# Row one-hot of an adjacency build made by ScalarE (Abs, then Relu) instead of by a VectorE compare, in a graph-network kernel

## The edit

VectorE's compare for the row one-hot is gone. The keys of a band are now kept as `128 j - key` (negated, with the band's offset added) for the row; ScalarE makes `Abs(column + that)`, the distance from the key, into `off_row` (two buffers), and then `Relu(1 - distance)` into `row_hot`, which is one where the distance is zero and zero elsewhere. It does so up to two steps (`AHEAD`) ahead of the eviction at which it stands, within one chunk. TensorE waits for both one-hots of a step. The one-hot buffers are four instead of five. Band 0 has its negated keys in `first_rows`; a band's keys are waited for with `near_kept` one higher, since `first_rows` counts too. Two semaphores of the setup are merged into others.

```diff
-HOT_BUFS = 5
+HOT_BUFS = 4
+AHEAD = 2
...
+        first_rows = plane_part(band_tiles[0])
+        off_row = plane_part(2 * P // 2).bitcast(BF16).rearrange("p (u r) -> p u r", u=2)
...
                     pe.wait_ge(build_hot, t + 1)
+                    pe.wait_ge(row_hot_made, t + 1)
...
             if j > 3:
                 dve.wait_ge(build_hot, first_step[j - 2])
-            dve.tensor_copy(near_keys[:, j % 3, :, 0:band_tiles[j]],
-                            keys[:, :, bass.ds(start, band_tiles[j])]).then_inc(near_kept, 1)
+                dve.wait_ge(row_hot_made, first_step[j - 2])
+            dve.tensor_scalar(near_keys[:, j % 3, 0, 0:band_tiles[j]], keys[:, 0, bass.ds(start, band_tiles[j])], -1.0,
+                              float(P * j), ALU.mult, ALU.add)
+            dve.tensor_copy(near_keys[:, j % 3, 1, 0:band_tiles[j]],
+                            keys[:, 1, bass.ds(start, band_tiles[j])]).then_inc(near_kept, 1)
...
                         if j > 0:
-                            dve.wait_ge(near_kept, j)
+                            dve.wait_ge(near_kept, j + 1)
                     if t >= HOT_BUFS:
                         dve.wait_ge(build_used, t - HOT_BUFS + 1)
-                    of = near_keys[:, j % 3, :, n] if j else keys[:, :, n]
-                    dve.tensor_scalar(row_hot[:, t % HOT_BUFS, :], column_iota[:, 0:P], float(P * j), of[:, 0:1],
-                                      ALU.add, ALU.is_equal)
-                    dve.tensor_scalar(column_hot[:, t % HOT_BUFS, :], column_iota[:, :], of[:, 1:2], None,
+                    of = near_keys[:, j % 3, 1, n:n + 1] if j else keys[:, 1, n:n + 1]
+                    dve.tensor_scalar(column_hot[:, t % HOT_BUFS, :], column_iota[:, :], of, None,
                                       ALU.is_equal).then_inc(build_hot, 1)
...
-            for j in bands_built(turn_end[c], turn_end[c + 1]):
+            def off_rows(t):
+                j, n = steps[t]
+                act.wait_ge(near_kept, j + 1)
+                if t >= 2:
+                    act.wait_ge(row_hot_made, t - 1)
+                bias = near_keys[:, j % 3, 0, n:n + 1] if j else first_rows[:, n:n + 1]
+                act.activation(off_row[:, t % 2, :], column_iota[:, 0:P], ACT.Abs, bias=bias).then_inc(off_row_made, 1)
+
+            def rows(t):
+                act.wait_ge(off_row_made, t + 1)
+                if t >= HOT_BUFS:
+                    act.wait_ge(build_used, t - HOT_BUFS + 1)
+                act.activation(row_hot[:, t % HOT_BUFS, :], off_row[:, t % 2, :], ACT.Relu, bias=ones[:, 0:1],
+                               scale=-1.0).then_inc(row_hot_made, 1)
+
+            here = [first_step[j] + n for i in range(turn_end[c], turn_end[c + 1]) for g in range(TURN_GROUPS)
+                    for j, n in build_at.get((i, g), ())]
+            for t in here[:1]:
+                off_rows(t)
+            for t in here[:AHEAD]:
+                if t < here[-1]:
+                    off_rows(t + 1)
+                rows(t)
+            for t in here:
+                if t + AHEAD <= here[-1]:
+                    if t + AHEAD < here[-1]:
+                        off_rows(t + AHEAD + 1)
+                    rows(t + AHEAD)
+                j, n = steps[t]
+                if n < band_tiles[j] - 1:
+                    continue
                 k, at = j // strip_bands, j % strip_bands * BAND
                 q = k % 2
```

More of the change, by code:

```diff
@@ L320, in gnn_kernel @@
         weights_in = sem("weights_in")
-        bias_in = sem("bias_in")
         raw_in = sem("raw_in")
@@ L341, in gnn_kernel @@
         key_step = sem("key_step")
-        below_made = sem("below_made")
         rest_made = sem("rest_made")
         near_kept = sem("near_kept")
+        off_row_made = sem("off_row_made")
+        row_hot_made = sem("row_hot_made")
         build_hot = sem("build_hot")
@@ L465, in setup_sync @@
                 sp.dma_start(raw_w[:, k:k + n, :] if n > 1 else raw_w[:, k, :], block_in).then_inc(raw_in, 16)
-            sp.dma_start(proj_bias[:, :], proj_b.rearrange("(p a) -> p a", a=1)).then_inc(bias_in, 16)
+            sp.dma_start(proj_bias[:, :], proj_b.rearrange("(p a) -> p a", a=1)).then_inc(raw_in, 16)
             for k, w in enumerate(conv_ws):
@@ L558, in setup_vector @@
                               ALU.is_lt, ALU.mult).then_inc(key_step, 1)
-            dve.wait_ge(below_made, 1)
+            dve.wait_ge(turned, 4 * blocks + 1)
             dve.memset(below_row[:, 0:1], 0.0)
@@ L629, in setup_tensor @@
             pe.wait_ge(const_ready, 7)
-            pe.wait_ge(raw_in, 16 * len(raw_loads))
+            pe.wait_ge(raw_in, 16 * (len(raw_loads) + 1))
             for k in range(n_raw):
@@ L652, in setup_tensor @@
                                start=(k == into * key_blocks), stop=(k in (key_blocks - 1, 2 * key_blocks)))
-            mm.then_inc(below_made, 1)
+            mm.then_inc(turned, 1)
         def turn_groups(i):
@@ L807, in build_keys @@
             dve.wait_ge(key_step, made + 6)
+            dve.tensor_scalar(first_rows, keys[:, 0, 0:band_tiles[0]], -1.0, None, ALU.mult).then_inc(near_kept, 1)
         def drop_dense(dve):
@@ L1754, in _ @@
                 act.copy(to, raw_bank(k)).then_inc(raw_used, 1)
-            act.wait_ge(bias_in, 16)
             passes("scalar", act)
```

## What the kernel has to compute

```python
h = relu(x @ proj_w.T + proj_b)
for l in range(2):
    trans = einsum('nh,tdh->tnd', h, edge_W[l])          # 8 edge types
    agg = segment_sum(trans[edge_type, src], dst)
    h = relu(gru_cell(agg, h, ...))
x = layernorm(x + h @ out_w.T + out_b)

# edges plus one self loop per node; deg counts both; dinv = deg ** -0.5
def conv(x, W, R, act):
    agg = segment_sum((x @ W)[row] * (dinv[row] * dinv[col])[:, None], col)
    agg = agg + x @ R if R is not None else agg
    return relu(agg) if act else agg
y = conv(conv(conv(x, W1, R1, True), W2, R2, True), W3, None, False) @ Wh + bh
out = layernorm(x + y)
```

## Where the time went without the edit

| | before |
|---|---|
| measured time, median of 3 | 7,384.09 us |
| the profiled execution's own time / its span | 7,403.2 / 7,401.4 us |
| granted TensorE clock, mean | 0.82 |
| TensorE matmul busy | 5,725.8 us (77%) |
| GpSimd busy | 5,128.9 us (69%) |
| VectorE busy | 3,027.2 us (41%) |
| ScalarE busy | 972.4 us (13%) |
| the build's first and last matmul start | 2,344.8 and 4,446.4 us |
| row one-hots (line 773), column one-hots (line 775) | 1,919 of each |
| eviction casts (line 837) | 1,008 |

### One profiled run, no edit

How to read it: one execution, slowest core, us unless ns; L and a number is a source line. 1 busy time by engine, 2 the same in 40 slices (tenths; PEclk the granted TensorE clock), 3 DMA queues, 4 the chain that set the end, 5 groups by cost and what they waited for, 6 DMA issues and landing times. The chain is left out here.

```text
span 7401.4 us, 87001 instructions
## 1 busy us (share of the span) xinstructions
PE 5725.8 (77%) x26411; PEld 3457.1 (47%) x26411; DVE 3027.2 (41%) x8732; ACT 972.4 (13%) x1887; POOL 5128.9 (69%) x5246
## 2 busy tenths in 40 slices
PE   8766777777776777777777777898878888788887
PEld 3344444444444444444444444454544555445454
DVE  2122222222224777787777774222231222312234
ACT  5200000011111012223333331000000000000000
POOL 0477777777775777777666665776667767677776
PEclk9755556667777888888888987999879998899998
DMA  7422222323332223333333434787757777577775
GB/s 248 153 53 54 67 67 82 92 86 103 109 109 89 77 86 100 111 121 129 125 123 125 130 119 149 220 256 241 230 176 230 240 233 228 167 230 230 227 237 161
DMA packets 730954, 1112.76 MB, mean 150 GB/s; under 512 B 103248, under 2 KB 558395, under 8 KB 722339
## 3 DMA queue, kind: packets, MB, share of 16 engines
q1 hardware_dynamic: 554019, 661.98, 27.7%
q0 software_dynamic: 167296, 342.96, 16.8%
q10 hardware_dynamic: 9216, 102.76, 3.5%
HBM read 815.74 MB, written 291.56 MB: 150 GB/s over the span
## 5 line engine op out<-in xcount | busy, mean ns | idle before, releaser
L997 POOL DMA_INDIRECT rows<-type_table,idx x3128 | 3067.8, 981 | 1158.9 <-issue 922.1
L680 PE MATMUL bank<-onehot,rows 128*128 128x128 f32 x10456 | 2103.2, 335 | 901.3 <-DMA rows<-type_table,idx 490.3
L997 POOL DMA_INDIRECT rows<-conv_table,idx x2100 | 2037.9, 970 | 836.2 <-issue 604.0
L680 PEld LDWEIGHTS bank<-onehot,rows 128*128 128x128 f32 x10456 | 1690.7, 225 | 1349.6 <-DMA rows<-type_table,idx 784.6
L919 PE MATMUL bank<-sums 128*128 128x512 bf16 x7056 | 1673.6, 391 | 19.7 <-DVE sums L941 10.5
L708 DVE TENSOR_TENSOR sums<-sums,bank 128x128 f32 (+1 forms) x1307 | 425.9, 326 | 3042.3 <-PE bank L680 3002.5
L745 PE MATMUL bank<-sums 128*128 128x392 bf16 x3838 | 897.0, 353 | 275.8 <-ACT sums L837 215.9
L919 PEld LDWEIGHTS bank<-sums 128*128 128x128 bf16 x7056 | 709.1, 101 | 802.5 <-issue 102.5
L696 DVE TENSOR_TENSOR onehot<-offset,window_iota 128x512 f32<-128x512 f32 x1307 | 889.9, 686 | 26.5 <-issue 22.8
L775 DVE TENSOR_SCALAR sums<-sums 128x784 bf16<-128x784 f16 x1919 | 841.1, 438 | 0.3 <-issue 0.2
L745 PEld LDWEIGHTS bank<-sums 128*128 128x128 bf16 x3838 | 356.9, 102 | 716.2 <-DVE sums L775 379.2
(11 more groups left out here) (157 smaller groups left out, 2107.2 us busy)
## 6 DMA issues: line engine op xcount, KB each, us to landing
sums<-strip_dram SPq DMA_DIRECT2D x168, 1792.0 KB
sums<-split_dram SPq DMA_DIRECT2D x156, 672.0 KB
strip_dram<-sums ACTq DMA_DIRECT2D x64, 1568.0 KB
type_table<-nodes_region SPq DMA_DIRECT2D x194, 512.0 KB, 3.0
rows<-type_table,idx POOLq DMA_INDIRECT x3128
rows<-conv_table,idx POOLq DMA_INDIRECT x2100
split_dram<-sums SPq DMA_DIRECT2D x72, 384.0 KB, 3.0
state_in<-state_dram SPq DMA_DIRECT2D x96, 256.0 KB, 4.1
```

What stands on the lines that cost most here:

```text
L680: mm = pe.matmul(bank[:, g % 2, 0:WINDOW], rows[:, k, :], onehot[:, g % 2, t, :], start=(t == 0), stop=(t == GROUP - 1))
L997: pool.indirect_dma_start(rows[:, k, :], None, gathered[number], bass.IndirectOffsetOnAxis(ap=idx[:, at:at + 1], axis=0)).then_inc(row_lan ...
```

## A guess before measuring

The build's pace was to pass from VectorE at 4.83 us a group to ScalarE at 4.95: some 35 us more over 303 groups, plus 5 us for chunk ends and less made ahead, giving 7,425 us, range 7,290 to 7,560.

## Measured

The edit cost 4.9% of the run time.

The changed kernel took 7,762.4 us (median of 8 runs, 7,753.7 to 7,770.2); the ratio to the kernel before is 1.0494, 95% interval 1.048 to 1.0507. The ratio is against the kernel before in the same session, whose eight runs lay between 7,382.2 and 7,410.3 us but for one slow one of 12,635.5. That makes the change some 360 us slower, where 7,425 us was forecast and 7,560 was the upper end of the range.

The account below looks back on a forecast made before the run.

Parts of the forecast that it names:

- ScalarE's price: Build, ScalarE: Abs and Relu at 0.31 us each, 0.62 a step; 4.9 to 5.0 us a group with casts and waits.
- The pace of before: Build before the change: VectorE's summed work about 4.9 us a group, with 4.83 us between two chunk ends agreeing.
- VectorE as the limit of before: Build's second phase: VectorE paces the step; the change takes 268 ns a step off it, 1.4 us a group.
- ScalarE's idle time of 979 us: Build, ScalarE before its casts: this idle time was to take 966 us of new work, 1,558 steps at 0.62 us.
- The 5 us for fewer one-hot buffers and only two steps ahead: Chunk ends: ScalarE stops building while serving them, with two steps ahead and four buffers instead of five; 5 us added.
- The way to the other side: Build: ScalarE instruction at 0.25 us, GpSimd's gathers hold the kernel, about 7,280 us; faster by over 0.3% had chance 0.31.

## Afterwards

### Why the prediction was wrong

The forecast was 7,425 us. It took the build before to be paced by VectorE at 4.83 us per edge group (four tiles of edges, with some five build steps beside them), and after by ScalarE at some 4.95. The measured time was 7,762 us, 4.9% slower than before. The direction was right, and so was ScalarE as the new limit. Two steps failed: the pace of before and its cause (it was 4.0 us a group, set by TensorE and ScalarE's casts in turn, not by VectorE), and the price of ScalarE's work (0.79 us a step instead of 0.62 to 0.67). Both made the loss look smaller than it was.

**The main cause.** The change puts two instructions a step on ScalarE, 0.79 us, beside two eviction casts a band. A band of three steps, with no edge group in it, then needs 2.92 us of ScalarE without a pause, where the whole band took 1.97 us before. Eight bands with their edge groups went from 18.5 to 26.5 us in the median, and the last 320 bands, all of three steps, took 299 of the 362 us that the build grew by. With one ScalarE instruction a step instead of two and all waits kept, the kernel took 7,446.6 us, so 316 us hang on ScalarE's second instruction and the wait that comes with it.

**ScalarE's price, forecast 0.62 us a step and some 0.67 with a wait, measured 0.79.** The spacing of two instructions, 0.31 us, was right (0.29 to 0.31 in all runs). The wait of an Abs (the distance from the key) for the Relu (the one-hot) issued just before it, put at some 50 ns, costs 0.17 to 0.19 us: the Abs starts 0.48 us after that Relu instead of 0.29. With four distance buffers, so that the Abs waits for a Relu three steps farther up in ScalarE's order instead of one, a step took 0.60 us, a band 2.52, and the kernel 7,585.1 us: 177 us of the loss came back with this one wait. The figure of 0.31 was right by luck. It was read from a Relu without a bias from memory (629 ns for 512 columns, 380 for 212); the durations were 403 and 388 ns, as a Tanh with a bias from memory, less 384 columns at 0.83 ns, 402 ns, would have told. Its row in the same list of forms before:

```profile
L1264 ACT ACTIVATE nodes_region<-nodes_region,gate_bias 128x512 f32<-128x512 f32 x48 | 34.6, 721 | 50.1 <-DVE nodes_region L1257 50.1
```

The spacing is the duration less an overlap of some 0.1 us.

The Trainium skill, "ScalarE: Activation LUTs", section "What ACT_TABLE_LOAD costs", gives both: about 280 ns + 0.833 ns a column with a bias from memory, an estimate of 387 ns for 128 columns, and an overlap of about 93 ns between back-to-back instructions, so 294 ns of spacing. This trace agrees with 388 to 403 ns and 0.29 to 0.31 us.

**The pace of before, forecast 4.83 us a group, measured 4.0.** This is an error of 0.8 us a group, about as large as that of ScalarE's side (26.50 / 24 x 5.16 = 5.7 us a group after, against 4.95). Two starts of TensorE's matmuls, 4.83 us apart, in the chain of waits were read as one group apart; between them lay two bands of three steps, six steps, while a group stands beside 5.16 steps on average. In the same chain, three edge groups start 3.6 and 4.5 us apart. The strip, eight bands or 24 steps, took 18.47 us, which is 18.47 / 24 x 5.16 = 4.0 us a group. VectorE's sum seemed to confirm 4.83, because it added mean durations (268 + 440 ns) of instructions that overlap: from start to start a step was 0.50 us. With the true 4.0, even the forecast 4.95 us a group would have meant up to 303 x 0.95 = 290 us more for the 303 groups counted, not 35.

**VectorE as the limit of before: not shown by the sum, and wrong.** With the row compare gone from VectorE and made by no engine, the kernel took 7,423.1 us, no faster (ratio 1.0027). A band took the same 1.97 us: six matmuls of 1.30 us and 0.67 us in which TensorE waits for the eviction. With each of ScalarE's casts cut from 392 to 192 columns and VectorE as loaded as before, the kernel took 7,340.0 us (ratio 0.9907). So the change moved work from an engine whose time had no price to the engine that already stood in the loop of every band.

**ScalarE's idle time of 979 us, held against 966 us of new work.** The forecast let the new work just fit into that idle time. It was counted over the whole stretch, chunk ends included, where ScalarE waits for the GRU and norm stages and can't build, and against the shorter step. At 0.79 us the 1,558 steps need 1,231 us, more than all that idle time.

**The 5 us for fewer one-hot buffers and only two steps ahead.** Small, as forecast. With five one-hot buffers, three steps ahead and one more key buffer the changed kernel took 7,761.6 us against 7,762.4, and on top of four distance buffers 7,588.5 against 7,585.1 us.

**The way to the other side** (a ScalarE instruction of 0.25 us, the build held by GpSimd's gathers, 7,280 us) had no room either: relieving VectorE at no cost gave no time. GpSimd's gathers do seem to hold the early part of the build, before the change as well: until 2,937 us the strips came only 6 us later, and from 2,650 to 2,950 us GpSimd waited 3.0 us for TensorE before and 3.4 after. The forecast had one pace for the whole build.

Left open: the granted clock of TensorE between 3,300 and 3,950 us fell from 0.90 to 0.81 after the change, while TensorE's busy time in that stretch fell from 481.5 to 450.9 us, and a column matmul went from 339 to 372 ns there. The windows of this stretch, before and after (engines' busy us, then granted clock, DMA share, GB/s):

```profile
3300.00:3950.00 650.00, 481.54 (x2443) 283.68 (x2443) 506.75 (x1807) 217.34 (x454) 453.27 (x450) 0.90 0.39 128
```

```profile
3300.00:3950.00 650.00, 450.90 (x1918) 263.37 (x1918) 365.81 (x1099) 462.97 (x1281) 361.77 (x366) 0.81 0.31 100
```

These clocks are means over a stretch with both levels of TensorE's clock, 1.2 and 2.4 GHz: the eight matmuls of an edge group took 1.05 us at some places of it after the change and 1.92 at others. With four distance buffers the mean was 0.89 again, and with one ScalarE instruction a step 0.88. So a part of the 177 and of the 316 us may be the clock, in the bands that share their time with an edge group; no run held the clock still. The bands in which ScalarE has no wait for TensorE after the change can't be longer for it, and they grew from 1.97 to 2.92 us.

### What to carry to other kernels

Price an instruction by the distance from its start to the next start in the timeline, not by its mean duration: here adding durations made VectorE look 40% dearer than it was, and a wait for the instruction just before made a ScalarE pair 30% dearer than two spaced instructions. Before moving work off an engine, find the loop that sets the pace and count units of work between two of its starts; here it ran through TensorE and ScalarE's casts, and the change loaded just that loop. An engine without idle time isn't yet the limit: VectorE had next to none, and relieving it gained nothing. Two buffers between two dependent instructions of one engine are too few if the producer's reuse waits for the consumer issued immediately before it.

### What the runs showed of the hardware

Two ScalarE instructions of 128 columns with no wait on each other start 0.29 to 0.31 us apart, although each lasts 0.39 to 0.40; one that waits for the end of the one before it starts 0.48 us after that one's start. Two VectorE compares of 128 and 784 columns, of 0.25 and 0.42 us, start 0.17 and 0.33 us apart.
